# Third stage of a fused decoder layer: the causal mask as sixteen 32x32 products behind the scores, and the last chunk of the gated product stacked into one pass

**Profiler page.** The page is one execution under the profiler, slowest core; times in us unless marked ns, Lnnn a source line. Parts: engine busy times, 40 slices in busy tenths (PEclk is TensorE's granted clock), DMA queues, the critical chain, the costliest instruction groups (busy, mean ns, idle before and its releaser), DMA issues.

```text
span 886.5 us, 21236 instructions
## 1 busy us (share of the span) xinstructions
PE 810.7 (91%) x7219; PEld 699.5 (79%) x7219; DVE 724.2 (82%) x1689; ACT 560.2 (63%) x1518; POOL 276.6 (31%) x443
## 2 busy tenths in 40 slices
PE   7778799999999999999999999999999999988875
PEld 4567678888888888888898888888898888867644
DVE  4777789898988989898998989898998989784642
ACT  3463548577676758577666758577667758575541
POOL 0021514234251524234251514333251514233211
PEclk8899999999999999999999999999999999999999
DMA  8310111202020110102020111202020111101010
GB/s 295 101 42 25 48 50 37 61 19 84 18 83 6 47 53 36 59 18 83 18 83 6 55 45 36 65 12 83 18 83 6 59 41 36 55 2 49 8 54 7
DMA packets 31223, 44.02 MB, mean 50 GB/s; under 512 B 2512, under 2 KB 23120, under 8 KB 31184
## 3 DMA queue, kind: packets, MB, share of 16 engines
q1 hardware_dynamic: 27696, 32.93, 10.9%
q0 software_dynamic: 2048, 6.30, 2.4%
q10 hardware_dynamic: 1440, 4.28, 1.5%
HBM read 28.81 MB, written 14.70 MB: 49 GB/s over the span
## 4 chain that ended last, share of the span: by engine, by line
PE 56%; DVE 16%; ACT 15%; issue 8%; DMA 2%; POOL 2%; SPq 1%; DVEq 0%; ACTq 0%; POOLq 0%
PE bank L1131 14%; ACT w_raw_or_stage_c L721 9%; PE bank L1235 4%; PE bank L1253 4%; PE bank L1315 3%; PE bank L1509 3%; PE bank L1390 3%; PE bank L1323 3%; PE bank L1139 3%; PE bank L1293 3%; PE bank L1147 3%; ACT L721 2%; PE bank L1415 2%; DVE prob L915 2%; PE bank L1435 2%
## 5 line engine op out<-in xcount | busy, mean ns | idle before, releaser
L676 ACT ACTIVATE prob<-bank,b_folded 128x256 f32<-128x256 f32 x128 | 53.7, 471 | 99.9 <-PE bank L1131 99.7
L870 DVE TENSOR_TENSOR a_s<-bank,const 128x512 f32<-128x512 f32 x112 | 72.6, 685 | 47.5 <-PE bank L1235 25.8
L721 ACT ACTIVATE w_raw_or_stage_c<-bank,c_nmax 128x128 f32<-128x128 f32 x256 | 90.2, 403 | 3.2 <-DVE c_nmax L1044 3.0
L538 POOL DMA_INDIRECT out<-w_raw_or_stage_c,row_of_slot_out x16 | 17.3, 1081 | 182.1 <-DVE w_raw_or_stage_c L1098 182.1
L721 ACT ACTIVATION_READ_ACCUMULATOR w_raw_or_stage_c<-bank,c_nmax 128x1 f32 x256 | 62.0, 242 | 0.0
L787 DVE TENSOR_TENSOR b_s_lo<-prob,b_s_hi 128x512 fp32r<-128x512 f32 x64 | 43.2, 675 | 21.0 <-ACT b_s_hi L563 21.0
L1426 PE MATMUL bank<-const,w_raw_or_stage_c 128*128 128x128 f32 x256 | 40.3, 280 | 16.6 <-ACT w_raw_or_stage_c L721 16.6
L860 DVE RECIPROCAL a_e<-a_e 128x512 f32<-128x512 f32 x16 | 53.5, 3342 | 0.0
L1426 PEld LDWEIGHTS bank<-const,w_raw_or_stage_c 128*128 128x128 f32 x256 | 28.0, 140 | 26.1 <-ACT w_raw_or_stage_c L721 16.9
L1131 PE MATMUL bank<-b_s_hi,w_mlp_hi 128*128 128x256 f32 x256 | 45.1, 298 | 2.5 <-ACT prob L676 1.4
L1044 DVE TENSOR_REDUCE c_nmax<-bank 128x4 f32<-128x512 f32 x64 | 41.7, 677 | 6.4 <-PE bank L1415 6.4
(11 more groups left out here) (256 smaller groups left out, 2698.7 us busy)
## 6 DMA issues: line engine op xcount, KB each, us to landing
token_rows<-norm_x_rms SPq DMA_DIRECT2D x16, 513.0 KB, 3.9
x_in<-in_x SPq DMA_DIRECT2D x16, 256.0 KB, 3.4
x<-in_x SPq DMA_DIRECT2D x16, 256.0 KB, 2.8
qc<-in_ctx SPq DMA_DIRECT2D x16, 256.0 KB, 2.7
b_f<-in_ctx_t SPq DMA_DIRECT2D x16, 256.0 KB, 2.9
out<-w_raw_or_stage_c SPq DMA_DIRECT2D x16, 256.0 KB, 2.2
w_raw_or_stage_c<-in_w ACTq DMA_DIRECT2D x4, 512.0 KB, 5.8
w_raw_or_stage_c<-in_w_gu ACTq DMA_DIRECT2D x4, 341.0 KB, 3.1
```

Source lines behind the costliest of these rows:

```text
L676: act_in(prob[:, 2 * (j % 2) + n, :], b0[:, n * T:(n + 1) * T], ACT.Gelu, bias=b1p[:, f:f + 1]).then_inc(b_gelu.sem, 1)
L721: act_in(c_e[g % 2][:, j * R:(j + 1) * R], C_SCORES[g][:, j * R:(j + 1) * R], ACT.Exp, bias=c_nmax[:, n:n + 1], accum_out=c_den[:, head:he ...
L870: tt(heads(A_MASKED[t][n][:, :]), heads(A_SCORES[n][:, :]), tri.unsqueeze(1).broadcast_to([P, 4, P]), ALU.mult).then_inc(a_scput.sem, 1)
```

**Starting point.**

| | before |
|---|---|
| time, median of 3 | 887.1 us |
| span of the profiled execution | 886.5 us |
| TensorE (PE) busy | 810.7 us (91%), 7219 instructions |
| VectorE (DVE) busy | 724.2 us (82%), 1689 |
| ScalarE (ACT) busy | 560.2 us (63%), 1518 |
| GpSimd (POOL) busy | 276.6 us (31%), 443 |
| chain that ended last | PE 56%, DVE 16%, ACT 15%, issue 8% |
| the four mask products of a round (L1410), median of one | 379 ns, 64 in all |

**Computes.**

```python
q, k, v = jnp.moveaxis(qkv, 2, 0)                       # CAP = 128 tokens, 16 heads of 16
att = jnp.einsum('bqhd,bkhd->bhqk', q, k) / math.sqrt(HD)
mask = jnp.triu(jnp.ones((CAP, CAP), bool), 1)
att = jnp.where(mask, -jnp.inf, att)
att = jax.nn.softmax(att, axis=-1)
o = jnp.einsum('bhqk,bkhd->bqhd', att, v).reshape(Bq, CAP, Dq)
x_attn = o @ W_out.T
h2 = rmsnorm(x_sel + x_attn, g2)
x_ff = jax.nn.silu(h2 @ W1.T) * (h2 @ W2.T) @ W3.T      # 682 gated features
x_proc = x_sel + x_attn + x_ff
```

**Modification.** The mask of the scores is no longer four 128-row products ahead of them but sixteen products behind them, each from 32 rows of the identity to 32 partitions of a bank (tiles of 32x32); the mask buffer holds the four strips of 32 rows of the mask, repeated in every row group. The first score product of each bank now opens the sum. In the gated product, the 42 live rows of the last chunk are written three times, one after the other (42 + 84 columns, by one more VectorE instruction); after the transpose and the high part, the low buffer of that chunk becomes high, high, low, and the corresponding rows of W3's low buffer high, low, high, so that one product takes the place of three. So `c_ff_1` has seven products instead of nine, and its low parts are written by two VectorE instructions instead of one. The order list is now kept for each engine by itself; it holds the same steps in the same order as before, but for the place where one weight load is prepared in the first round (`c_wa`, before after `c_h2lo` ahead of `a_qout`).

```diff
-        mask_bf = sb("mask_bf", [P, P], BF16)
+        mask_bf = sb("mask_by_strip", [P, 4, P], BF16)
...
-                    tt(mask_bf[:, :], tri, ident, ALU.subtract).then_inc(v_zero.sem, 1)
+                    for j in range(4):
+                        ts(mask_bf[:, j, :], C["iota_row"], C["row_of_block"][:, j:j + 1], NEG, ALU.is_gt, ALU.mult) \
+                            .then_inc(v_zero.sem, 1)
...
@@ split_weights: the last weight load @@
-                    if loads[n][3:]:
+                    if n == len(loads) - 1:
+                        whole = 2 * D
+                        tt(loads[n][2][1][:, 0:whole], full[:, 0:whole], high[:, 0:whole], ALU.subtract)
+                        stt(loads[n][2][1][:, whole:], high[:, whole:], C["w_stack"], full[:, whole:], ALU.mult, ALU.add) \
+                            .then_inc(raw_lo.sem, 1)
+                    elif loads[n][3:]:
...
@@ c_gate_ @@
                     stt(act[:, at:at + n], half, c_r2q[:, 0:1], up_bank[:, 0:n], ALU.mult, ALU.mult) \
                         .then_inc(c_gate.sem, 1)
+                    if j:
+                        again = [a[:, n - TAIL:n].unsqueeze(1).broadcast_to([P, 2, TAIL]) for a in (half, up_bank)]
+                        stt(act[:, FF:FF + 2 * TAIL].rearrange("p (u n) -> p u n", u=2), again[0], c_r2q[:, 0:1], again[1],
+                            ALU.mult, ALU.mult).then_inc(c_gate.sem, 1)
...
@@ c_gtlo_ @@
-                    low(flat(act_t[1][:, 3 * j:3 * j + 3, :]), G_BANK[j][:, 0:3 * P],
-                        flat(act_t[0][:, 3 * j:3 * j + 3, :]), c_gtlo)
+                    n = 3 - j
+                    low(flat(act_t[1][:, 3 * j:3 * j + n, :]), G_BANK[j][:, 0:n * P],
+                        flat(act_t[0][:, 3 * j:3 * j + n, :]), c_gtlo)
+                    if j:
+                        stt(act_t[1][:, 5, :], act_t[0][:, 5, :].bitcast(F32), C["act_stack"], G_BANK[j][:, 2 * P:3 * P],
+                            ALU.mult, ALU.add).then_inc(c_gtlo.sem, 1)
...
@@ c_score_ @@
-                for bk in C_SCORES:
-                    mm(heads(bk[:, :]), ident_bf[:, :], mask_bf[:, :].unsqueeze(1).broadcast_to([P, 4, P]),
-                       start=True, stop=False, skip_group_check=True)
                 for c in range(DC):
                     for n, bk in enumerate(C_SCORES):
                         r = 32 * n
-                        last = mm(bk[:, 2 * c * R:2 * (c + 1) * R], cq[r:r + 32, c, :],
-                                  ck[r:r + 32, c, :, :].rearrange("p m k -> p (m k)"), start=False, stop=True,
+                        mm(bk[:, 2 * c * R:2 * (c + 1) * R], cq[r:r + 32, c, :],
+                           ck[r:r + 32, c, :, :].rearrange("p m k -> p (m k)"), start=c == 0, stop=False,
+                           skip_group_check=True)
+                for j in range(4):
+                    for n, bk in enumerate(C_SCORES):
+                        r = 32 * n
+                        last = mm(heads(bk[32 * j:32 * j + 32, :]), ident_bf[r:r + 32, r:r + 32],
+                                  mask_bf[r:r + 32, j, :].unsqueeze(1).broadcast_to([32, 4, P]), start=False, stop=True,
                                   skip_group_check=True)
...
@@ c_ff_ @@
-                            pe.wait_ge(*c_gtlo(b, j + 1))
-                        for k in range(3 * j, 3 * j + 3):
+                            pe.wait_ge(*c_gtlo(b, 2 * j + 1))
+                        for k in range(3 * j, 3 * j + 3 - j):
                             last = mm(c1[:, 0:D], act_t[p][:, k, :], w3[q][:, k, :], start=j == 0 and a == 0 and k == 0,
-                                      stop=j == 1 and a == 2 and k == 5, skip_group_check=True)
+                                      stop=False, skip_group_check=True)
                     if j:
+                        pe.wait_ge(*c_gtlo(b))
+                        last = mm(c1[:, 0:D], act_t[1][:, 5, :], w3[1][:, 5, :], start=False, stop=True,
+                                  skip_group_check=True)
                         last.then_inc(c_ff.sem, 1)
```

More of the change, by code:

```diff
@@ L23 @@
 FFP = 768
+TAIL = FF % P
 FG = 342
@@ L35 @@
 for _name, _n in (("ident", P), ("iota", 1), ("even", 1), ("odd", 1), ("minus_half", TT), ("den_eps", 1),
-                  ("tri_ones", P), ("head_block", P), ("tie_bound", TT * T), ("iota_row", P), ("token", TT)):
+                  ("tri_ones", P), ("head_block", P), ("tie_bound", TT * T), ("iota_row", P), ("token", TT), ("act_stack", 1), ("w_stack", 1), ("row_of_block", 4)):
     CONST[_name] = slice(_at, _at + _n)
@@ L40 @@
 EARLY = CONST["tri_ones"].start
[L44 to L58, removed]
-SKEW = {"a": 0, "b": 1, "c": 2}
-STEPS = [(name.rstrip("+"), SKEW[name[0]] + name.count("+")) for name in ORDER]
-FIRST = STEPS[0][0]
-WEIGHTS_AT = {(0, "c_w0"): 2, (0, "a_qout"): 1, (0, "c_w1"): 1, (1, "c_w2"): 1, (1, "c_w3"): 1, (1, "c_w4"): 2, (1, "c_w5"): 1, (1, "c_w6"): 1, (1, "c_w7"): 1, (1, "c_w8"): 1, (1, "c_w9"): 1}
@@ L65 @@
-WARM_AT = {(0, 'a_q'): 2, (0, 'a_ktp'): 3, (1, 'a_state'): 3, (1, 'a_score_0'): 1, (1, 'a_score_1'): 5, (1, 'a_att_0'): 3, (1, 'a_proj'): 9, (1, 'b_rtp'): 2, (1, 'b_sid'): 1, (2, 'a_score_0'): 1, (2, 'b_htp'): 1, (2, 'b_up_0'): 2, (2, 'a_att_0'): 1, (2, 'b_up_3'): 1, (2, 'c_sbc'): 3, (2, 'b_sid'): 1, (3, 'c_ht'): 2, (16, 'c_etp_3'): 1, (16, 'c_gu_0'): 1, (16, 'c_idx'): 3, (17, 'b_htp'): 1, (17, 'b_up_1'): 2, (17, 'c_etp_0'): 1, (17, 'c_etp_2'): 1, (17, 'c_etp_3'): 1, (17, 'c_xo'): 1, (17, 'c_idx'): 2, (18, 'c_ht'): 6, (18, 'c_score'): 1, (18, 'c_etp_0'): 4, (18, 'c_etp_1'): 1, (18, 'c_etp_2'): 1, (18, 'c_etp_3'): 1}
+ORDER = {
+    "PE": """
@@ new lines @@
+c_w2 b_fd+ c_ff_0++ a_state+ a_den+ c_w6 c_ff_1++ c_w8 c_ht+ a_score_0+ b_htp+ c_qk+ b_up_0+ c_w4 a_score_1+ c_v+
+a_att_0+ b_up_1+ a_att_1+ b_down_0+ c_w1 b_up_2+ c_score+ b_up_3+ c_w7 a_proj+ c_w3 b_down_1+ b_down_2+ c_w0 c_etp_0+
+b_down_3+ c_etp_1+ c_w9 c_etp_2+ a_tp c_etp_3+ b_v c_dtp+ c_att+ c_xo+ a_q c_h2tp+ a_k c_w5 c_gu_0+ c_sbc a_val c_idx
+c_gu_1+ c_wa b_dtp b_rtp c_gu_2+ b_sid c_gtp_0+ c_gtp_1+ a_ktp
+""",
+    "ACT": """
+c_w2 c_gthi_0++ c_ob+ c_gthi_1++ a_kput+ a_mask+ c_w6 a_dput+ c_w8 c_hput+ b_hhi+ c_qkput+ c_w4 b_gelu_0+ c_w1 c_vput+
@@ new lines @@
+b_ghi_0+ b_gelu_1+ b_ghi_1+ c_w7 b_gelu_2+ c_w3 b_ghi_2+ a_yhi+ b_gelu_3+ c_w0 c_exp_0+ b_ghi_3+ c_exp_1+ c_w9
+c_exp_2+ c_exp_3+ b_tanhk a_thi c_dbc+ c_dput+ c_w5 b_tanhq c_h2sq+ b_vput c_h2hi+ c_wa a_qout b_log c_tanh_0+ a_kout
+c_tanh_1+ b_dput b_rput a_vput b_sexp
+""",
+    "DVE": """
+c_w2 c_gtlo_0++ b_fput+ b_fmean+ a_sput+ c_gtlo_1++ c_hsc+ b_fnormed+ c_w6 a_scput_0+ a_scput_1+ b_hlo+ a_scput_2+
+a_scput_3+ c_w8 a_mean a_scput_4+ c_w4 a_scput_5+ a_scput_6+ a_scput_7+ c_w1 b_glo_0+ c_y++ a_dinv+ c_w7 b_glo_1+ a_y+
@@ new lines @@
+b_glo_2+ c_max_0+ c_w3 c_max_1+ a_ylo+ c_max_2+ a_normed c_w0 a_done+ b_mean c_max_3+ c_w9 b_glo_3+ c_etput_0+
+b_normed b_o+ c_etput_1+ b_omean+ c_dinv+ c_etput_2+ c_w5 c_keep+ c_etput_3+ b_onormed+ b_done+ c_o+ c_mean a_tlo
+c_h2put+ b_pnorm c_h2lo+ c_wa c_normed b_diff c_rscore b_vq c_rank c_sel b_ratio c_idxput a_phi_q c_gate_0+ a_phi_k
+c_gate_1+ a_csum a_kq
+""",
+    "POOL": """
+b_frstd+ c_put++ a_rstd b_rstd b_qb b_orstd+ c_rstd c_h2rms+ c_rms1 c_obs c_hx+ c_pick b_kept b_fb2
+""",
+}
@@ new lines @@
+SKEW = {"a": 0, "b": 1, "c": 2}
+STEPS = {eng: [(name.rstrip("+"), SKEW[name[0]] + name.count("+")) for name in order.split()]
+         for eng, order in ORDER.items()}
+RAMP_ORDER = {
+    "PE": {
+    },
+    "ACT": {
+    },
+    "DVE": {
+    },
+    "POOL": {
+    },
+}
+OWN = {eng: {i: [(name, dict(STEPS[eng])[name]) for name in order.split()] for i, order in orders.items()}
+       for eng, orders in RAMP_ORDER.items()}
+WEIGHTS_AT = {(0, "c_w0"): 2, (0, "c_wa"): 1, (0, "c_w1"): 1, (1, "c_w2"): 1, (1, "c_w3"): 1, (1, "c_w4"): 2, (1,
+    "c_w5"): 1, (1, "c_w6"): 1, (1, "c_w7"): 1, (1, "c_w8"): 1, (1, "c_w9"): 1}
@@ L66 @@
+WARM_AT = {(0, "a_ktp"): 3, (0, "a_q"): 2, (1, "a_att_0"): 3, (1, "a_proj"): 9, (1, "a_score_0"): 1, (1, "a_score_1"):
+    5, (1, "a_state"): 3, (1, "b_rtp"): 2, (1, "b_sid"): 1, (2, "a_att_0"): 1, (2, "a_score_0"): 1, (2, "b_htp"): 1,
[3 rows of a table added]
+    "c_etp_3"): 1, (18, "c_ht"): 6, (18, "c_score"): 1}
 WARM_START = 14
-FILL = 1 + max(skew for _, skew in STEPS)
+FILL = 1 + max(skew for steps in STEPS.values() for _, skew in steps)
 class Signal:
@@ L98, in final, with rounds @@
     return isinstance(b, int) and b == B - 1
-def rounds(eng, steps, weights=None, warm=None):
+def rounds(eng, engine, steps, weights=None, warm=None):
+    order, own = STEPS[engine], OWN[engine]
     def one(i, outside=True):
-        for name, skew in STEPS:
+        for name, skew in (own.get(i, order) if outside else order):
             if weights and outside and (i, name) in WEIGHTS_AT:
@@ L323, in decoder @@
         c_gu, c_tanh, c_gate, c_gtp, c_gthi, c_gtlo, c_ff, c_y = (
```

(21 more changed lines are left out.)

**Predicted.** The prediction took TensorE to bound the stretch from gated product to scores, until VectorE or ScalarE comes last. Savings of 3 + 2 - 0.5 = 4.5 us gave 882.6 us, range 877 to 889.5.

**Effect.** New time over old: 0.9960, so close to no change.

The changed kernel took 883.1 us (median of 6 runs, 881.84 to 885.62) beside 887.2 us of the kernel before (6 runs, 886.18 to 887.96): 0.9960 of it, 95% interval 0.9946 to 0.9973, so 4.1 us less by the medians. The profiled execution spans 880.3 us.

What follows compares the result with a forecast made beforehand.

Steps and rivals of the forecast that it cites:

- The mask: Mask products of the scores: sixteen at 34 ns plus a shape change, 0.7 us instead of 0.88, saving 3 us in all.
- the chain hangs on TensorE where the change acts: From gated product to scores, TensorE savings count in each of 16 sequences, until VectorE or ScalarE comes last.
- The change of tile shape: On TensorE, from scores to mask: one more change of tile shape, an estimated 0.15 us a round.
- The gated product: Two of nine products fewer save 0.24 us, VectorE takes part back: 0.12 us a round, 2 us in all.
- The further gate instruction: VectorE's gate instruction of 84 columns, about 0.33 us, while TensorE is busy: costs 0 to 0.05 us a round, 0.5 in all.
- The other side: Mask column groups take turns, 0.88 us, and VectorE's 0.45 us a round lands on the chain: 890.3 us; slower: chance 0.14.

**Why the prediction was right in its sum and wrong in its parts.**

**What was measured, and its main cause.** The change made the kernel 4.1 us faster (883.1 against 887.2 us; ratio 0.9960, 0.9946 to 0.9973), and the cause is the mask: with the mask changed alone and the gated product as before, the kernel took 882.9 us beside 887.7. A round is the stretch, 49.7 us before, in which the kernel takes one more of the 16 sequences; the sixteen mask products hold 0.36 us of its chain of waits where four products of 128 rows held 0.88. The forecast of 882.6 us, with a range of 877 to 889.5, holds the result. That it came within 0.5 us is luck: the mask gave more than twice the 3 us counted for it, fewer products in the gated product gave less than the 2 us counted for them, and a stop of VectorE that the forecast didn't have took 1.6 us back. What the forecast had right is that the chain hangs on TensorE where the change acts, and that the mask there gets cheaper.

**The mask: right direction, too small a gain.** The forecast took 34 ns an instruction, the pace of the products of linear attention with tiles of 128x32, and came to 0.7 us instead of 0.88, 0.2 us a round and 3 us in all. That term was mis-sized. The trace before has those products in groups of four, 7 ns apart within a group and 0.11 us from group to group, so the 34 ns come from dividing the turns of eight groups by 32 and aren't the time of an instruction. That four such tiles fill the array fits this and was not tried by itself. The sixteen products on 32x32 tiles start 3 to 4 ns apart; one has a median of 385 ns, and all sixteen together cover 0.43 us. TensorE before, and then with the change:

```profile
426.56 0.62 PE L1131 MATMUL bank<-b_s_lo,w_mlp_hi 128*128 128x256 f32 x4
427.02 1.04 PE L1410 MATMUL bank<-mask_bf,ident_bf 128*128 128x512 bf16 x4
427.98 1.15 PE L1415 MATMUL bank<-c_k_by_parity,c_q 32*128 32x256 f32 x16
429.06 0.74 PE L1131 MATMUL bank<-b_s_hi,w_mlp_hi 128*128 128x256 f32 x4
```

```profile
423.36 0.62 PE L1175 MATMUL bank<-b_s_lo,w_mlp_hi 128*128 128x256 f32 x4
423.91 1.15 PE L1456 MATMUL bank<-c_k_by_parity,c_q 32*128 32x256 f32 x16
424.98 0.43 PE L1462 MATMUL bank<-mask_by_strip,ident_bf 32*32 32x512 bf16 x16
425.35 0.74 PE L1175 MATMUL bank<-b_s_hi,w_mlp_hi 128*128 128x256 f32 x4
```

The stretch from the last products ahead of the scores to the first behind them went from 2.50 to 1.99 us, 0.51 us a round. With the mask alone a round became 0.40 us shorter, 6.4 us over 16 sequences, more than twice what was forecast. When all sixteen products read the same 32 rows, so that only the four column groups could work at once, the time from their first start to the next product rose from 0.37 to 1.00 us and the kernel took 891.7 us beside 887.7: row groups count. Column groups count as well, since sixteen products through one row group took about as long (1.07 us) as four of 128 rows, each of which spans all column groups (1.04 us).

This agrees with the Trainium skill, "TensorEngine Tiling (Array Packing)", section Key Properties, by which different tiles load weights and multiply in parallel. The Trainium skill, "TensorE: Matmul & The Clock Gate", section "Measured speedup vs the span model", gives about 4 ns of issue for each further tile; an estimate by it is 385 + 15 x 4 = 445 ns, beside 0.43 us in the trace.

**The change of tile shape.** The forecast added 0.15 us for one more of them, from scores to mask. No row stood behind that figure, and no run measured such a change by itself. From the first score product to what follows it is 1.07 us with the 32x32 tiles behind it and 1.08 before, and from the first mask product to the next product 0.37 us, less than the 385 ns that one of them lasts; whatever the change of shape costs is inside these. The place was a small gain: with the mask as four products of 128 rows, moving it from ahead of the scores to behind them, with as many changes of shape, made a round 0.10 us shorter (49.64 to 49.55 us). The Trainium skill, "TensorEngine Tiling (Array Packing)", section Key Properties, says that changing the tiling mode drains TensorE; no run here shows that drain by itself.

**The gated product: the gain was taken back.** The forecast had two products fewer save 0.24 us a round and VectorE give back half, so 0.12 us were left. Only 0.03 us were left: 1.23 us instead of 1.26 from the first product to the transposes of the next sequence, as both steps of TensorE that read a new VectorE result now start about 0.3 us after it. The low part of two chunks ends at 408.70 and its product starts at 409.01; the row of the next transposes ends at 409.22 and they start at 409.47. The mechanism was named, the wait for that row, and its size was missed: by these rows the products weren't the limit any more, VectorE's three instructions in a row were. With the gated product alone a round became 0.05 us shorter, 0.8 us in 16 instead of 2.

**The further gate instruction.** It took 0.30 us (0.33 expected), and the rounds with the gated product alone show no loss from it: off the critical path, as forecast.

**What the forecast didn't have: where the instructions stand.** The gated product alone was slower than the kernel before, 890.6 us beside 887.7 (ratio 1.0027, 1.0015 to 1.0038), although its rounds were shorter. VectorE stood still for 1.76 us in the first round behind the kernel's loop, in which the steady rounds run. The change's own trace has the same stop, and TensorE waits 1.6 us for it:

```profile
762.69 1.29 DVE L906 TENSOR_TENSOR a_s<-bank,const 128x512 f32<-128x512 f32 x2 [1.45 <-PE bank L1297]
765.51 0.69 DVE L906 TENSOR_TENSOR a_s<-bank,const 128x512 f32<-128x512 f32 x1 [1.53 <-issue]
```

This is VectorE in the changed kernel; [1.53 <-issue] is time in which it waited for nothing that the profile shows. The kernel before with eleven empty memsets on VectorE ahead of the rounds, and nothing else, got a stop of 1.67 us at the same operation and took 889.5 us beside 887.9 (1.0018, 1.0009 to 1.0028). VectorE's program stands eleven instructions further on there in the change too. With the mask alone, which adds two instructions and not eleven, the stop (1.65 us) came eight instructions later in the round than in the kernel with the memsets; with what was added ahead of them, the two stops stand within one instruction of each other. So about 1.6 us of the gain were lost because VectorE's program grew by a few instructions. In the traces one packet of the queue that carries instructions moves close to the start of each such stop and the next one 2.4 to 2.7 us later (763.7 and 766.1 us in the change). That VectorE waits for its next instructions is likely from that, but it was only argued; the kernel before has such a pair of packets too (776.6 and 778.9 us), and VectorE isn't idle for more than 0.40 us around it.

**The sum.** A round is 0.42 us shorter, 6.7 us in 16; the stop takes 1.6 back, which leaves 5.1, and the medians differ by 4.1. The interval of the difference is 2.4 to 4.8 us by the ratio, so the missing 1.0 us stays open. The clock may have a part in it: the two longest of the six executions (885.6 us) have the lowest mean granted clock, 0.983 beside 0.984 to 0.987, and with the mask alone the two longest (887.5 and 885.7 us) have 0.977 and 0.979 beside 0.984 to 0.987. In the profiled executions, one of each, the sum closes better: TensorE is 6.70 us ahead of the kernel before at its last products ahead of the stop, 5.08 at the first after it, and 6.2 at the end.

**Where 0.51 us became 0.42.** Behind the scores the chain of waits leaves TensorE for ScalarE, which takes a product's result, loads a table and computes the exponentials of stage c, and it comes back to TensorE with the transposes of these. Both ends, before and then with the change:

```profile
430.78 0.04 ACT prob L676
...
439.21 0.66 PE bank L1426 x4
```

```profile
427.07 0.04 ACT prob L707
...
435.61 0.66 PE bank L1473 x4
```

ScalarE's part took 8.43 us and now takes 8.54, so 0.11 of the 0.51 us are lost there; the gated product adds 0.03. TensorE itself comes to the projection of linear attention earlier and waits for its low part: 0.75 us between two groups of products that were 0.47 apart. That wait is off the chain, as the transposes wait for ScalarE all the same.

**The other side.** The strongest way to a slower kernel had the column groups take turns, 0.88 us for the mask and 890.3 us in all. They don't: the sixteen products cover 0.43 us. The run with one row group, where the mask took 1.00 us, shows what turns cost: 891.7 us, with the stop of VectorE in it.

**What to carry to other kernels.**

Small products on separate 32x32 tiles cost about one of them (here 0.43 us for sixteen of 0.385 us), and not their number, as long as they spread over row groups and column groups alike; price them by the duration of one, and not by the pace of a neighbour that already fills the array. Before counting a TensorE saving, measure how long after the producing instruction each product starts: where that is the same short time at every step (here about 0.3 us), the producer sets the pace and fewer products are worth little (here 0.03 of 0.24 us). And when a change loses time that its rounds don't show, look for a stop without a releaser where the program leaves its loop, and test it with empty instructions in the kernel before.

**What was not expected of the hardware.**

- Sixteen products with tiles of 32x32 (512 bf16 columns, 385 ns each) cover 0.43 us together; with one row group for all of them, 1.07 us.
- Eleven VectorE instructions more ahead of the loop brought a stop of 1.67 us far behind it and 1.6 us on the time; in the change and the other variants the stop was 1.5 to 1.8 us.
- After TensorE had been idle for 1.88 us at this stop (gated product alone), its clock was granted at 0.50, 1.2 GHz, until about 776 us and the products cost 1.55 us more; after 1.64 us idle (the whole change) and 1.78 us (the padded kernel) it stayed at 1.00. These are single executions, and the length of the pause isn't shown to decide: with the mask in 128 rows behind the scores the clock was also granted at 0.50 from 838.8 us on, after pauses of 0.52 and 0.47 us.
